# Which engine makes an early remainder and the sums of one weight tile

**Profiler page.** One profiled execution on the slowest core, in us unless ns is written; L12 is line 12 of the kernel. 1 busy time (PEld: TensorE's weight loads), 2 busy tenths in 40 slices (PEclk: granted clock), 3 DMA queues, 4 the chain that ended last, 5 costly groups with the idle time before them and its releaser, 6 DMA issues.

```text
span 75.1 us, 1119 instructions
## 1 busy us (share of the span) xinstructions
PE 71.0 (94%) x378; PEld 58.8 (78%) x378; DVE 54.2 (72%) x152; ACT 45.8 (61%) x69; POOL 4.7 (6%) x12
## 2 busy tenths in 40 slices
PE   4999999999799999999999999999999999999950
PEld 4933499999799988888877888878888878888940
DVE  4779999999997499999999989999989230000000
ACT  1998965999968999671175990277970360330520
POOL 4500000000054040000000000000000000000000
PEclk9999999999999999999999999999999999999998
DMA  0799999999308808113303033303033214033142
GB/s 20 177 283 385 395 362 284 389 387 387 141 9 135 144 4 140 71 69 140 137 11 144 0 140 140 116 24 140 0 140 140 89 50 148 26 113 140 65 144 70
DMA packets 7190, 11.08 MB, mean 147 GB/s; under 512 B 1808, under 2 KB 2096, under 8 KB 7184
## 3 DMA queue, kind: packets, MB, share of 16 engines
q1 hardware_dynamic: 6560, 10.16, 38.7%
q0 software_dynamic: 432, 0.79, 6.1%
q10 hardware_dynamic: 192, 0.06, 0.4%
HBM read 5.89 MB, written 4.19 MB: 134 GB/s over the span
## 4 chain that ended last, share of the span: by engine, by line
PE 86%; ACT 10%; issue 0%; DVE 0%
PE ps L485 59%; PE ps L462 12%; PE ps L443 5%; ACT z_hi L363 4%; ACT z_lo L367 4%; PE ps L438 3%; PE ps L527 3%; PE ps L480 2%; ACT raised L373 2%; PE ps L469 1%; ACT x_sb L431 1%; DVE one_w L558 0%
## 5 line engine op out<-in xcount | busy, mean ns | idle before, releaser
L485 PE MATMUL ps<-z_hi,m_lo 128*128 128x512 f32 (+1 forms) x68 | 17.7, 381 | 0.0
L485 PE MATMUL ps<-z_lo,m_hi 128*128 128x512 f32 (+1 forms) x68 | 17.5, 380 | 0.0
L485 PE MATMUL ps<-z_hi,m_hi 128*128 128x512 f32 (+1 forms) x68 | 17.4, 377 | 0.0
L391 ACT ACTIVATE x_sb<-ps 128x512 f32<-128x512 f32 x15 | 8.9, 594 | 13.7 <-PE ps L485 13.7
L462 PEld LDWEIGHTS ps<-blocks,x_sb 128*128 128x128 f32 x128 | 15.3, 192 | 1.5 <-issue 1.0
L462 PE MATMUL ps<-blocks,x_sb 128*128 128x128 f32 x128 | 15.6, 275 | 0.4 <-ACT z_lo L367 0.4
L485 PEld LDWEIGHTS ps<-z_lo,m_hi 128*128 128x128 f32 x68 | 12.1, 188 | 2.8 <-ACT m_hi L386 0.6
L485 PEld LDWEIGHTS ps<-z_hi,m_hi 128*128 128x128 f32 x68 | 12.4, 188 | 2.4
L485 PEld LDWEIGHTS ps<-z_hi,m_lo 128*128 128x128 f32 x68 | 12.1, 189 | 2.2
L381 ACT ACTIVATE raised<-kept,top_step 128x512 f32<-128x512 f32 x18 | 12.1, 719 | 2.0 <-DVE kept L702 2.0
L702 DVE SCALAR_TENSOR_TENSOR kept<-norm,top,raised 128x512 f32<-128x512 f32 x18 | 12.7, 746 | 0.7 <-ACT raised L381 0.7
(11 more groups left out here) (88 smaller groups left out, 62.0 us busy)
## 6 DMA issues: line engine op xcount, KB each, us to landing
x_sb<-in_x SPq DMA_DIRECT2D x8, 512.0 KB, 6.4
out<-x_sb SPq DMA_DIRECT2D x15, 256.0 KB, 2.4
w_sb<-in_weight SPq DMA_DIRECT2D x4, 256.0 KB, 5.5
fixed<-delta POOLq DMA_DIRECT2D x2, 256.0 KB, 3.9
lora_sb<-in_lora SPq DMA_DIRECT2D x1, 256.0 KB, 3.9
fixed<-in_weight SPq DMA_DIRECT2D x1, 256.0 KB, 7.4
w_sb<-delta POOLq DMA_DIRECT2D x1, 256.0 KB, 4.0
out<-x_sb SPq DMA_DIRECT2D x2, 128.0 KB, 1.9
```

Source lines behind the costliest of these rows:

```text
L391: nc.scalar.activation(out_sb[:, n], out_bank(n), ACT.Copy).then_inc(out_copied, 1)
L485: made = nc.tensor.matmul(dst, mm[:, u, g * P:(g + 1) * P], zz[:, g, n_cols], start=first and g == 0, stop=last and g == G - 1)
```

**Starting point.**

| quantity | before |
|---|---|
| median of 3 runs | 76.93 us |
| the profiled execution's own time | 76.96 us |
| its span | 75.1 us |
| TensorE matmul busy | 71.0 us (94%) |
| VectorE busy | 54.2 us (72%) |
| ScalarE busy | 45.8 us (61%) |
| granted TensorE clock, mean | 0.996 of full |

**Computes.**

```python
lora_delta = lora_B @ lora_A * (32.0 / 64)                    # [512, 512]
cb = codebook / clip(max(abs(codebook)), 1e-8)                # 64 levels
scale = exp(scale_log)                                        # per row and group of 128
wg = (weight + lora_delta).reshape(512, 4, 128)
normalized = wg / scale
idx = searchsorted((cb[:-1] + cb[1:]) * 0.5, normalized, side='left')
w = (cb[idx] - normalized) + normalized
w_eff = (w * scale).reshape(512, 512) + lora_delta
x = x + x @ w_eff.T                                           # x [64, 32, 512]
x = x + einsum('bct,bcd->bdt', x, weights[condition])         # 16 experts, [32, 32] each
```

**Change tried.** VectorE's early remainder is that of pair 2 and not of pair 3, and stands earlier in its program; ScalarE takes pair 3, after it has rounded pair 4. TensorE's less_high follows DVE_LOW, so it is made for pair 3 and not for pair 2. The three adding DMAs and the second load of the weight's tile 1 are gone, and VectorE makes wg and fixed of tile 1 as it does for the other tiles.

```diff
-ADDED = 1
-DVE_LOW = (3, 6, 7)
+DVE_LOW = (2, 6, 7)
...
@@ block.sync
-            sp.dma_start(fixed[:, ADDED], weight[ADDED * P:(ADDED + 1) * P]).then_inc(w_again, 16)
...
@@ block.gpsimd
-            pool.wait_ge(delta_ready, ADDED + 1)
-            pool.wait_ge(w_in[ADDED], 16)
-            pool.wait_ge(w_again, 16)
-            pool.dma_start(w_sb[:, ADDED], delta[:, ADDED], accum_op=ALU.add).then_inc(delta_on_wg, 16)
-            pool.dma_start(fixed[:, ADDED], delta[:, ADDED], accum_op=ALU.add).then_inc(delta_on_fixed, 16)
-            pool.wait_ge(delta_on_fixed, 16)
-            pool.dma_start(fixed[:, ADDED], delta[:, ADDED], accum_op=ALU.add).then_inc(delta_on_fixed, 16)
...
@@ block.scalar
             low_z(1)
             raise_early(2)
             round_z(3)
-            low_z(2)
+            round_z(4)
+            low_z(3)
             raise_early(3)
-            round_z(4)
             round_z(5)
             low_z(4)
...
@@ normalize(u)
-                if u == ADDED:
-                    dve.wait_ge(delta_on_wg, 16)
-                else:
-                    dve.wait_ge(wg_ready[u], 1)
+                dve.wait_ge(wg_ready[u], 1)
...
@@ add_identity(u)
-                if u == ADDED:
-                    dve.wait_ge(delta_on_fixed, 32)
-                else:
-                    need(made[u])
+                need(made[u])
...
@@ add_half_chained()
                 six = step_over(0, 6)
                 seven = step_over(0, 7)
+                low_z(DVE_LOW[0])
                 need(max(a, six))
                 a = run(V.tensor_tensor(acc[:], acc[:], jump[:, 2], ALU.add))
                 cut_early(2)
                 need(max(a, seven))
                 a = run(V.tensor_tensor(acc[:], acc[:], jump[:, 3], ALU.add))
-                low_z(DVE_LOW[0])
                 kept_all = cut_early(3)
                 add_identity(0)
...
@@ the loop over tiles 1 to 3
-                if u != ADDED:
-                    add_lora(u)
+                add_lora(u)
                 normalize(u)
                 start_chains(u)
                 low_m(u - 1)
-                if u != ADDED:
-                    make_fixed(u)
+                make_fixed(u)
                 cut_links(u, 1)
```

More of the change, by code:

```diff
@@ L158, in build @@
         scaled = sem("scaled")
-        w_again = sem("w_again")
-        delta_on_wg = sem("delta_on_wg")
-        delta_on_fixed = sem("delta_on_fixed")
         wg_ready = [sem(f"wg_ready{u}") for u in range(OC)]
@@ L655, in normalize @@
             def normalize(u):
-                if u == ADDED:
-                    dve.wait_ge(delta_on_wg, 16)
-                else:
-                    dve.wait_ge(wg_ready[u], 1)
+                dve.wait_ge(wg_ready[u], 1)
                 dve.wait_ge(scaled, 1)
-                sum_u = w_sb[:, u] if u == ADDED else wg[:, u]
                 V.tensor_tensor(norm[:, u].rearrange("p (g i) -> p g i", g=G),
-                                sum_u.rearrange("p (g i) -> p g i", g=G), of_groups(rscale[:, u]), ALU.mult
+                                wg[:, u].rearrange("p (g i) -> p g i", g=G), of_groups(rscale[:, u]), ALU.mult
                                 ).then_inc(normed[u], 1)
```

**Estimate beforehand.** TensorE, busy for 94% of the span, was taken to bound the kernel. Its 0.4 us early gain was to be lost at turn(1) with 0.3 us more: 76.93 + 0.3 = 77.2 us, range 76.5 to 77.9.

**After the run.** New time over old: 1.007, so slower.

The changed kernel takes 77.67 us (median of 22 runs, 76.88 to 78.18) against 76.98 us for the kernel before (median of 22, 76.44 to 77.88). The ratio is 1.007, with a 95% interval of 1.0043 to 1.0097. That is 0.54 us slower (0.33 to 0.75), small and clear of noise. The two medians stand 0.69 us apart, because the ratio leaves out the few slowest runs of each kernel.

The account below looks back on a forecast made before the run.

Parts of the forecast that it names:

- slower as the likelier of the other two: Whole kernel: slower by over 1% had chance 0.18, faster by over 1% 0.10, within 1% 0.72.
- the sum: Whole kernel: 76.93 us plus 0.3 us lost at turn(1) gives 77.2 us.
- the third raise: ScalarE, tile 0: moves from 19.82 to about 21.5 us, so the third cut starts at about 22.2 instead of 21.29.
- One term of the sum: TensorE, turn(1): ends at about 37.95 instead of 37.6 us, 0.3 us lost; 0.1 us may be added at m_lo.
- one step beside the sum: TensorE, early part: make_z(5) loses its 0.38 us wait, so product(0) begins about 0.4 us earlier.
- VectorE's wg and fixed of tile 1: VectorE: they add 0.69 and 0.6 us, the 1.32 us DMA wait goes; eff of tile 1 starts 0.6 us later.
- The strongest way to slower: Tile 1's chains: later raises delay each link, turn(1) and m_lo each 0.5 us later still, 78.0 us; slower over 1%: 0.18.

Follow-up runs that it names:

- a kernel with the same stages in its trace: The kernel before with the sums moved to VectorE, pairs unchanged, and ScalarE's third raise of tile 0 placed behind the rounding of pair 4; 77.00 us, 0.9985.

**Why the prediction was right, and where it was off.**

The forecast was 77.2 us, most likely within 1%, with slower as the likelier of the other two; 77.67 us and a ratio of 1.007 were measured. The mechanism behind the sum held: the third raise moves back, the DMA's wait no longer absorbs it, and turn(1) waits for VectorE. One term of the sum was too small by almost half, and one step beside the sum, a gain for TensorE ahead of turn(1), failed.

The main cause. The swap of the pairs puts ScalarE's third raise of tile 0 behind the rounding of pair 4, and that waits for TensorE's make_z(4). So VectorE's third cut no longer follows VectorE's own progress (9.33 to 9.34 us after its first wg, in all four traces with VectorE on pair 3, where TensorE started at 8.3 to 9.2 us) but TensorE's start (13.06 to 13.07 us after make_z(0), in all five traces with the change's order on ScalarE, with TensorE starting at anything from 8.4 to 10.4 us). The adding DMA's wait of 1.2 to 1.3 us used to stand behind that cut and would have swallowed the delay; the other half of the change took it away and filled it with work. From there VectorE runs without a pause to eff of tile 1, and TensorE waits for it at turn(1), the transposition of that tile (0.96 us instead of 0.44 in the chain of waits). From the start of make_z(0) to turn(2), the transposition of the next tile, it is 39.85 us in the changed kernel and 39.21 us before, 0.64 us more, where the ratio of 1.007 stands for 0.54 us (0.33 to 0.75). From turn(2) to the end both take the same, 28.60 and 28.53 us. An estimate from these figures closes the account: the medians of 77.67 and 76.98 us put the usual start of make_z(0) at 9.22 us in the changed kernel and 9.24 us in the kernel before, so the difference lies between make_z(0) and turn(2). The proof by intervention: with the same change but the third raise moved in front of one ScalarE copy, and VectorE's second cut in front of an addition so that the raise finds its input, the distance is 39.40 us and the time 0.997 of before (0.9933 to 1.0008) instead of 1.007 (1.0043 to 1.0097). Neither half of the change is slower alone: 0.998 with only the pairs swapped, 0.990 with only the sums moved.

Point by point:

- The early part was to gain: make_z(5) waits for nothing and the first product starts 0.4 us earlier. This step failed. From make_z(0) to the first product it was 17.71 us before and 17.76 us after. The wait of 0.38 us in front of make_z(5) went, but make_z(4), which lost the minus-identity product in front of it, now waits 0.19 us for the remainder of pair 1, and make_z(5), 0.72 us behind the start of the minus-identity products where a back-to-back series takes 0.54, again misses a little. When TensorE starts 1.9 us later it gains 0.2 us (17.51), half of what was expected. The miss did not touch the forecast time, because a gain ahead of turn(1) is lost in TensorE's wait there. Moving filler work from in front of one wait exposes the next one.
- The third raise was to move from 19.82 to about 21.5 us and the third cut to about 22.2. Right. With TensorE starting at 9.22 us, as in the trace that I read, that fixed distance gives 9.22 + 13.07 = 22.29 us. Why the trace of the changed kernel shows 21.51 us: TensorE started 0.77 us earlier in it.
- VectorE's wg and fixed of tile 1 were to cost 1.3 us and the DMA's wait to give 1.32 us back; with the late cut, eff of tile 1 starts 0.6 us later, at 36.6. Right for that start of TensorE: 22.29 + 14.36 = 36.65 us.
- Turn(1) was to end at 37.95 us instead of 37.6, a loss of 0.3 us, and 0.1 us might be added at m_lo of tile 1. This term was mis-sized. In the changed kernel turn(1) ended 1.52 us after eff of tile 1 began (35.87 to 37.39), not 1.35 as the forecast had it; 36.65 + 1.52 = 38.17 us, a loss of 0.56 us. With 0.08 us at the pass that needs m_lo of tile 1 (11.07 against 10.99 us for the 48 products between turn(1) and turn(2)) it makes 0.64 us. The forecast gave 0.3 to 0.4.
- The strongest way to slower, that the later raises hold up each link of tile 1's chains as well, did not come: cut to eff was 14.36 us in the changed kernel, the same as with only the sums moved.

Two executions of one kernel start TensorE at different moments, and that hid the effect in the first comparison: make_z(0) stands at 9.22 us in the trace of the kernel before and at 8.45 us in that of the changed kernel. The trace before has slower first products. The last product ahead of its low-rank ones took 1.06 us (0.79 in the changed kernel's trace), and one of its eight passes over the low-rank factors took 1.11 us where the others took 0.59; in the changed kernel's trace none of the eight took over 0.61. The profile's granted clock stands at 1.00 there, in this trace and in that of the changed kernel, so its rows do not show why. Nor does the mean of 0.996 for the trace before: its clock is at 1.00 until the last product, at 72.4 us, and falls only behind it (0.89 over the last 2.7 us), while another trace with such a slow pass (1.06 us) has a mean of 1.000. The Trainium skill, TensorE: Matmul & The Clock Gate, Part 1, says of the number of slow first products that "it's run-variable"; the traces here agree, with 3.43 to 3.67 us for these eight passes in seven kernels' chains of waits and 3.90 to 4.12 us in three.

What stays open: how much the sums alone gain, since six runs gave 0.990 and twelve of a kernel with the same stages in its trace 0.9985. TensorE started early in both traces (8.71 and 8.34 us). In the kernel with the early raise, where it started at 9.38 us, VectorE's m_lo of tile 0 waited 0.35 us for ScalarE's m_hi, and the 0.3 us that the sums gain in the trace may be lost in the same way when TensorE starts late; no trace of them shows it. It also stays open why one added operation of VectorE in tile 1, 0.60 us in the trace, showed as 0.2% over all runs. An estimate as above, from its median of 77.89 us and the 69.06 us from make_z(0) to the end in its trace, puts the usual start of make_z(0) in those ten runs at 8.83 us, 0.4 us earlier than in the changed kernel's 22. That would explain it, but the starts themselves were recorded in one run only.

**What to carry to other kernels.**

An engine's program order is a dependence. Before a copy or a rounding is moved in front of a short operation that another engine's chain needs, ask what that copy waits for: the chain behind it will from then on follow the slowest producer, including its run-to-run lateness. A wait in the profile is also a buffer: two edits that each cost nothing can cost together, when one adds a delay and the other removes the wait that hid it. And two traces are compared from each engine's own start, not from the start of the span.

**What the runs showed of the hardware.**

TensorE's start of make_z(0) moved from 8.34 to 9.38 us between executions of kernels with the same program up to there, while VectorE's first wg moved only from 11.56 to 11.95 us. In the changed kernel such a start goes into the time one for one: the time less the start of make_z(0) was 68.45 us with a start at 8.45 us and 68.41 us with one at 10.38. Two sources of lateness were seen: slower first products of TensorE (one of 128x512 at 1.11 us instead of 0.59), and, once, the load of the low-rank factors, which landed 4.7 us after its issue and held TensorE for 1.06 us. The 22 runs of the changed kernel spread over 1.3 us. An estimate, from these 68.45 us and the quickest and slowest of the 22 times, is that make_z(0) stood between 8.43 and 9.73 us, but these starts were not seen. The mean granted clock is a poor sign of it. The four runs of the changed kernel at 0.995 took 78.07 to 78.18 us, its slow end, but of the 23 runs of the kernel before that stood beside the kernel with the early raise, the ten below 1.0 have a median of 77.07 us and the thirteen at 1.0 one of 77.12. The three adding DMAs (0.75 MB) saved VectorE no time: each took 3.3 to 4.6 us from issue to landing in the three traces that have them, and with them replaced by 1.3 us of VectorE's work, eff of tile 1 came 0.3 us sooner after VectorE's first wg (23.69 us instead of 24.00).
